# Transposing x0 on VectorE and taking the gram matmuls in pairs on two row halves, in a three-layer interaction kernel

## The chip, the cores and the metric

The kernel runs on one core of a Trainium2 chip. The metric is the device time of one execution in microseconds. The kernel is written engine by engine: each of TensorE, VectorE, ScalarE, GpSimd and the DMA-issuing SyncE (SP) has its own list of instructions in program order, and they meet only at semaphores.

## The reference

Forty embedding rows of 16 numbers are looked up for each of 512 batch rows; with them as x0, three layers of a compressed interaction network and a small perceptron follow:

```python
B, M, D = (512, 40, 16)
DIMS = [128, 128, 128]
x = x0                     # x0: (512, 40, 16), gathered from 40 tables
for k in (k0, k1, k2):     # k0: (128,40,40), k1 and k2: (128,128,40)
    x = jnp.einsum('bhd,bmd,ohm->bod', x, x0, k)
    outputs.append(jnp.sum(x, axis=-1))
z = jnp.concatenate(outputs, axis=1)
h = jnp.concatenate([z, dense_ctx], axis=1)
h = jnp.maximum(h @ W_top1 + b_top1, 0.0)
h = jnp.maximum(h @ W_top2 + b_top2, 0.0)
y = h @ W_top3
```

## The kernel before

The batch is cut into 16 groups (`G`) of 32 rows; a group's 32 x 16 = 512 pairs of batch row and d are the columns of its matrices. A group is cut again into 4 tiles (`DG`) of 8 batch rows, 128 columns each. The stages of neighbouring groups are interleaved, and one pass of the main loop over `g` runs:

- **Layer 2 of group g**: 40 banks (`NQ`), ten for each tile. A bank is three matmuls of 512 columns (hi x hi, hi x lo, lo x hi of a split f32 product), written to one of five PSUM banks `ps_y` in turn. A reader scales each bank with columns of `x0_g` and adds up: VectorE for the banks marked V (four multiply-adds, into `sums`), ScalarE for those marked S (four scaled copies, the first two S banks of a tile straight to `sums`, the others to `scaled`, which GpSimd adds). `OWNER` says which; a TensorE bank waits for the reader of the bank five before. At the seventh bank of a tile VectorE reduces the tile before (`reduce_x2`) to `x2_k`, the layer's output with (batch row, d) on partitions.
- **Layer 1 of group g+1**: seven products on VectorE (`product`, at banks `PROD_Q`), and for each a pair matmul five banks later, accumulated in `ps_x1`. Then ScalarE and VectorE split the result (`x1_high`, `x1_low`), and VectorE sums it over d (`z0_sum`, bank 38).
- **x0 for group g+1**: `x0_g` holds x0 with (batch row, d) on partitions. TensorE makes it by four f32 transposes of 40 x 128 into `ps_tail` (`x0_blocks`, at bank `X0B_Q`, mostly 8), ScalarE copies it out (`x0g_out`).
- **Grams**: layer 3 needs, for each batch row, x2 times x0 summed over d. One tile's gram is one f32 matmul, `x2_k` (128 x 128) against `blocks` (128 x 328), in which x0 lies block-diagonally, 8 batch rows x 41 columns (40 of x0 and one of ones). The result goes to `ps_tail`; ScalarE copies it to `gram` two banks later. `GRAM` lists at which bank of which group each tile's gram stands.
- **DMAs on SP's queue**, in program order: loads of shifted x0 rows for the products (`load_second`, `load_first`), `lay_blocks` (eight DMAs from `x0_g` into `blocks`), `scatter` and `replicate` (gathered rows into `x0_t`).

After half the groups (group 8, `TURN`) layer 3 of the first half runs between the banks (`layer3`, 40 matmuls of 256 columns), in group 9 its perceptron (`mlp1`, `mlp2`, `mlp3`); the second half's follow behind the last bank, after the gram of the last tile. `mlp1` begins with a product of 16 rows (`dense_sb`), all else in it has 128.

Of the kernel before, what the change touches and what calls it, by code (L numbers as in the profile page):

```python
# [6 lines left out]
P = 128  # L7
GB = 32
G = B // GB
# [17 lines left out]
READERS = ("SVSVSVSVSV", "SVSSVSSVSV")  # L27
OWNER = "".join(READERS[j % 2] for j in range(DG))
# [9 lines left out]

SLOTS = 4
# [22 lines left out]
X0B_Q = [12 if g == TURN + 1 else 8 for g in range(G)]  # L62
GRAM = [((3, DG * g - 2), (13, DG * g - 1), (23, DG * g), (34, DG * g + 1)) for g in range(G)]
GRAM[0] = ((23, 0), (34, 1))
GRAM[TURN] = ((3, HT - 2), (10, HT - 1))
GRAM[TURN + 1] = ((1, HT), (4, HT + 1), (7, HT + 2), (16, HT + 3), (23, HT + 4), (34, HT + 5))
LAYER3_Q, LAYER3_STEPS = 13, 27
# [9 lines left out]
GW = KB * GM  # L77
# [9 lines left out]
def build(nc, ids, base, table, dense_t, k0a, k0b, k1, k2, w1, w1d, b1, w2, b2, w3, ident_in, mask_in, select_in, out):  # L87
    with ExitStack() as ctx:
# [17 lines left out]
        mask = sb("mask", [P, KB])  # L106
        dense_sb = sb("dense_sb", [ND, B])
# [11 lines left out]
        x0_g = sb("x0_g", [P, GR * DG, M])  # L119
# [10 lines left out]
        y_sb = sb("y_sb", [1, B])  # L130
# [66 lines left out]

        block = ctx.enter_context(nc.Block())

        @block.sync  # L200
        def _(sp):
            def scatter(g):
                sp.wait_ge(gathered[g % 2], 16 * TG * (g // 2 + 1))
                sp.wait_ge(x0g_full, g - 1)
                sp.wait_ge(prod_ready, (g - 1) * NPAIR)
                for j in range(SH):
                    n = -(-(GB - j) // SH)
                    sp.dma_start(x0_runs[0:M, g % 2, j::SH, :],
                                 row_runs[j * M:(j + 1) * M, g % 2, 0:n, :]).then_inc(x0m_in, 16)
# [28 lines left out]
            def lay_blocks(g):  # L238
                sp.wait_ge(x0g_ready, g + 1)
# [5 lines left out]
                for i in range(KB):  # L245
                    own = slice(i * D, (i + 1) * D)
                    sp.dma_start(blocks[own, g % 2, :, i * GM:i * GM + M],
                                 x0_g[own, k0:k0 + DG, :]).then_inc(blocks_in[g % 2], 16)
# [17 lines left out]
            for g in range(G):  # L266
                if g + 1 < G:
                    for t in range(SLOTS, NPAIR):
                        load_second(g + 1, t)
                    lay_blocks(g + 1)  # L270
# [4 lines left out]
                if g + 2 < G:  # L275
# [4 lines left out]
                    for t in range(1, SLOTS):  # L280
                        load_second(g + 2, t)
                if g == TURN + 1:
# [5 lines left out]
        def _(pe):  # L288
# [13 lines left out]
            def pair_matmul(L, t):  # L302
                if t == 0 and L:
                    pe.wait_ge(x1l_ready, L)
                    pe.wait_ge(z0_ready, L)
                pe.wait_ge(prod_ready, L * NPAIR + t + 1)
# [21 lines left out]
            def gram_block(n, x0_groups):  # L328
                g, k = n // DG, n % DG
                pe.wait_ge(x2_ready, n + 1)  # L330
                pe.wait_ge(blocks_in[g % 2], 16 * KB * (g // 2 + 1))
                pe.wait_ge(x0g_ready, x0_groups)
                if n:
                    pe.wait_ge(gram_ready, n)
                pe.matmul(ps_tail[:, 0:GW], x2_k[:, n % X2R, :], blocks[:, g % 2, k, :],  # L335
                          start=True, stop=True).then_inc(gram_full, 1)

            def x0_blocks(g, grams):
                if g < 2:
                    pe.wait_ge(x0_copied, g + 1)  # L340
                else:
                    pe.wait_ge(x0m_in, 16 * SH * (g - 1))
                if g:
                    pe.wait_ge(x0g_ready, g)
                if grams:
                    pe.wait_ge(gram_ready, grams)
                for k in range(DG):
                    ins = pe.transpose(ps_tail[:, k * M:(k + 1) * M], x0_t[0:M, g % 2, k * P:(k + 1) * P], ident[0:M, 0:M])  # L348
# [55 lines left out]
            grams = 0  # L404
# [13 lines left out]
            x0_blocks(0, 0)  # L418
            for g in range(G):
                x0_groups = g + 1  # L420
                for q in range(NQ):
# [5 lines left out]
                    if g + 1 < G and q == X0B_Q[g]:  # L427
                        x0_blocks(g + 1, grams)
                        x0_groups = g + 2
                    for at, n in GRAM[g]:  # L430
                        if at == q:
                            gram_block(n, x0_groups)
                            grams = n + 1
# [13 lines left out]
            gram_block(NT - 2, G)  # L447
            for o in range(O1):
                if o == 1:
# [5 lines left out]
            gram_block(NT - 1, G)  # L455
# [20 lines left out]
        def _(dve):  # L476
# [14 lines left out]
            def reduce_x2(n):  # L491
# [3 lines left out]
                if n >= X2R:  # L495
                    dve.wait_ge(gram_full, n - X2R + 1)
# [23 lines left out]

            def x1_low(L):
# [9 lines left out]
            def k1_low(c):  # L531
# [9 lines left out]
                            mask[:].unsqueeze(1).to_broadcast([P, 2 * DG, KB])).then_inc(blocks_init, 1)  # L541
# [12 lines left out]
            for g in range(G):  # L554
                dve.wait_ge(x0g_ready, g + 1)
                for q in range(NQ):
# [4 lines left out]
                    if q % NB == REDUCE_Q and g * DG + q // NB > 0:  # L561
                        reduce_x2(g * DG + q // NB - 1)
                    if g + 1 < G and q == X1_LOW_Q:
# [15 lines left out]
        def _(act):  # L579
# [22 lines left out]
            def x0g_out(g):  # L602
                act.wait_ge(x0g_full, g + 1)
                if g >= GR:
                    act.wait_ge(mac_done, (g - GR + 1) * NV * MB)
                    act.wait_ge(scaled_ready, (g - GR + 1) * NS)
                    act.wait_ge(blocks_in[g % 2], 16 * KB * (g // 2 - 1))
                k0 = g % GR * DG
                act.activation(x0_g[:, k0:k0 + DG, :].rearrange("p k m -> p (k m)"), ps_tail[:, 0:DG * M],  # L609
# [18 lines left out]
            def gram_out(n):  # L628
                act.wait_ge(gram_full, n + 1)
                if n >= HT:  # L630
                    act.wait_ge(z2_full, n // HT)
                    act.wait_ge(z1_ready, n // HT)
                elif n == 0:
                    act.wait_ge(k1l_ready, CHUNKS)
                k = n % HT
                act.activation(gram[:, :, k * KB:(k + 1) * KB], ps_tail[:, 0:GW].rearrange("h (b m) -> h m b", m=GM),  # L636
# [185 lines left out]
```

## Time and profile before

| | us |
|---|---|
| median of 3 runs | 687.15 (686.4 to 688.61) |
| profiled execution | 686.53 |
| its span | 684.4 |
| TensorE busy | 661.9 |
| VectorE busy | 529.6 |
| GpSimd busy | 465.7 |
| ScalarE busy | 444.2 |

The span runs from the first to the last instruction of the profiled execution. A TensorE matmul's duration includes its way through the array, so durations of neighbours overlap; what one costs is read from starts. Busy shares are means over the whole span.

### The profile page before, as it was taken

Reading aid. Unit: us, or ns where it says so; the run is one execution under the profiler, and the core shown is the slowest. Engines: PE = TensorE matmul, PEld = TensorE weight load, DVE = VectorE, ACT = ScalarE, POOL = GpSimd, SP = SyncE. Lnnn points to the kernel's source line nnn. Section 1 sums busy time; section 2 is a strip of 40 time slices with the busy share of each in tenths; the row PEclk is TensorE's granted clock in tenths of the full one; section 3 lists DMA queues with packets and bytes.
Section 4 is the critical chain, followed back from the end, with each engine's and each line's share of the span. In section 5 each row is a group of like instructions: output and inputs, shape, how many; then the busy total and the mean of one; then the engine's idle time right before and its main releaser. Section 6 shows DMA issues by size and latency. Waiting matters only on the chain.

```text
span 684.4 us, 10304 instructions
## 1 busy us (share of the span) xinstructions
PE 661.9 (97%) x2644; PEld 486.8 (71%) x2644; DVE 529.6 (77%) x1376; ACT 444.2 (65%) x1537; POOL 465.7 (68%) x406
## 2 busy tenths in 40 slices
PE   0999999999999999999899999999999999999998
PEld 0576767677777777676677776777777776767776
DVE  2578988988888989898864567888889898989910
ACT  1285857777777778685743554777777786858811
POOL 6787877878687868686753465686868685536610
DMA  7132255332313121322213002223131222210000
GB/s 238 48 97 52 74 168 167 96 86 52 89 50 91 47 67 47 69 70 55 75 50 89 2 17 51 75 52 90 49 92 42 57 61 60 71 42 2 0 1 0
DMA packets 54897, 45.20 MB, mean 66 GB/s; under 512 B 35264, under 2 KB 37944, under 8 KB 54584
## 3 DMA queue, kind: packets, MB, share of 16 engines
q1 hardware_dynamic: 48659, 39.74, 21.0%
q0 software_dynamic: 5632, 1.33, 2.2%
q10 hardware_dynamic: 549, 3.48, 1.5%
q8 instruction: 21, 0.34, 0.2%
q14 instruction: 36, 0.29, 0.1%
HBM read 9.31 MB, written 0.00 MB: 14 GB/s over the span
## 4 chain that ended last, share of the span: by engine, by line
PE 96%; DMA 2%; DVE 1%; ACT 1%; issue 0%; ACTq 0%
PE ps_y L324 22%; PE ps_y L325 22%; PE ps_y L326 22%; PE ps_x L307 14%; PE ps_tail L335 5%; PE ps_z L355 5%; DMA gram<-k 2%; PE ps_y L408 1%; PE ps_tail L348 1%; PE ps_y L292 1%; PE ps_y L468 1%; PE ps_z L393 1%; PE ps_z L366 0%; PE ps_z L361 0%; DVE sums L488 0%; PE ps_z L400 0%
## 5 line engine op out<-in xcount | busy, mean ns | idle before, releaser
L488 DVE SCALAR_TENSOR_TENSOR sums<-ps_y,x_g,sums 128x128 f32<-128x128 f32 x1152 | 319.6, 346 | 105.0 <-PE ps_y L326 96.6
L760 POOL TENSOR_TENSOR sums<-sums,scaled 128x512 f32<-128x512 f32 x224 | 289.3, 1292 | 140.5 <-ACT scaled L594 127.3
L594 ACT ACTIVATE scaled<-ps_y,x_g 128x128 f32<-128x128 f32 x896 | 254.0, 387 | 105.4 <-PE ps_y L326 105.4
L324 PE MATMUL ps_y<-k_hi,x_hi 128*128 128x512 f32 x640 | 315.2, 493 | 1.0 <-DVE x_lo L523 1.0
L325 PE MATMUL ps_y<-k_lo,x_hi 128*128 128x512 f32 x640 | 253.6, 396 | 0.0
L326 PE MATMUL ps_y<-k_hi,x_lo 128*128 128x512 f32 x640 | 252.1, 394 | 0.0
L728 POOL DMA_INDIRECT rows_in<-table,idx x176 | 175.6, 997 | 43.9 <-issue 35.8
L594 ACT ACTIVATE sums<-ps_y,x_g 128x128 f32<-128x128 f32 x512 | 146.6, 372 | 77.7 <-PE ps_y L326 76.8
L324 PEld LDWEIGHTS ps_y<-k_hi,x_hi 128*128 128x128 f32 x640 | 120.2, 188 | 52.3 <-issue 20.5
L325 PEld LDWEIGHTS ps_y<-k_lo,x_hi 128*128 128x128 f32 x640 | 120.6, 188 | 48.3 <-issue 22.9
L326 PEld LDWEIGHTS ps_y<-k_hi,x_lo 128*128 128x128 f32 x640 | 120.5, 188 | 29.5
L497 DVE TENSOR_REDUCE x_k<-sums 128x128 f32<-128x1024 f32 x64 | 127.8, 1996 | 1.5 <-issue 1.5
L307 PE MATMUL ps_x<-prod,pairs 120*128 120x512 f32 x224 | 113.5, 591 | 0.0
L518 DVE TENSOR_TENSOR prod<-second,ps_z 120x512 f32<-120x512 f32 x91 | 62.3, 684 | 0.0
L307 PEld LDWEIGHTS ps_x<-prod,pairs 120*128 120x128 f32 x224 | 42.3, 189 | 11.9 <-issue 2.2
L335 PE MATMUL ps_tail<-blocks,x_k 128*128 128x328 f32 x128 | 45.9, 440 | 1.6 <-ACT x_g L609 1.6
L355 PE MATMUL ps_z<-gram,k_sb 128*128 128x256 f32 x160 | 39.2, 380 | 1.6 <-ACT gram L636 1.6
L355 PEld LDWEIGHTS ps_z<-gram,k_sb 128*128 128x128 f32 x160 | 30.1, 189 | 10.3 <-issue 5.9
L636 ACT ACTIVATE gram<-ps_tail 128x328 f32<-128x328 f32 x64 | 30.1, 471 | 4.3 <-PE ps_tail L335 4.3
L335 PEld LDWEIGHTS ps_tail<-blocks,x_k 128*128 128x128 f32 x128 | 23.8, 188 | 8.1 <-issue 2.3
L408 PE MATMUL ps_y<-pairs 120*128 120x512 f32 x8 | 6.5, 985 | 15.7 <-DMA gram<-k 15.7
L571 DVE TENSOR_SCALAR h_sb<-ps_y,b_sb 128x256 f32<-128x256 f32 x2 | 1.0, 484 | 22.0 <-PE ps_y L376 22.0
(69 smaller groups left out, 158.2 us busy)
## 6 DMA issues: line engine op xcount, KB each, us to landing
second<-x_t SPq DMA_DIRECT2D x108, 240.0 KB, 3.3
first<-x_t SPq DMA_DIRECT2D x45, 80.0 KB
rows_in<-table,idx POOLq DMA_INDIRECT x176, 2.4
gram<-k ACTq DMA_DIRECT2D x1, 2560.0 KB, 13.3
k_sb<-k SPq DMA_DIRECT2D x1, 2560.0 KB, 10.3
x_t<-x_t SPq DMA_DIRECT2D x28, 80.0 KB
blocks<-x_g SPq DMA_DIRECT2D x128, 10.0 KB
x_t<-rows_in SPq DMA_DIRECT2D x28, 27.5 KB
```

Of the source, the lines that this page charges most:

```text
L307: pe.matmul(ps_x1[:], pairs[:, t * H:(t + 1) * H], prod[:, t % PR, :], start=(t == 0), stop=(t == NPAIR - 1)).then_inc(pair_mm, 1)
L324: pe.matmul(y[:], hi, k1_hi[:, ks], start=True, stop=False)
L325: pe.matmul(y[:], hi, k1_lo[:, ks], start=False, stop=False)
L326: pe.matmul(y[:], lo, k1_hi[:, ks], start=False, stop=True).then_inc(full, 1)
L335: pe.matmul(ps_tail[:, 0:GW], x2_k[:, n % X2R, :], blocks[:, g % 2, k, :], start=True, stop=True).then_inc(gram_full, 1)
L355: ins = pe.matmul(ps_z[:, 0:HB], k2_sb[:, m * H:(m + 1) * H], gram[:, m, :], start=(m == 0), stop=(m == M - 1))
L488: dve.scalar_tensor_tensor(out=acc, in0=y, scalar=s, in1=acc, op0=ALU.mult, op1=ALU.add).then_inc(mac_done, 1)
L497: dve.tensor_reduce(x2_k[:, n % X2R, :], sums[:, n % NJ].rearrange("p s o -> p o s"), AX.X, ALU.add).then_inc(x2_ready, 1)
L518: dve.tensor_tensor(prod[:, t % PR, :], src, ps_z[0:ROWS, :] if L in IN_PSUM else first[:], ALU.mult).then_inc(prod_ready, 1)
L594: ins = act.activation(dst[:, i * H:(i + 1) * H], ps_y[q % YR][:, i * H:(i + 1) * H], ACT.Copy, scale=x0_g[:, g % GR * DG + j, n * MB + i: ...
L728: pool.indirect_dma_start(rows_in[0:n, g % 2, t * D:(t + 1) * D], None, table, bass.IndirectOffsetOnAxis(ap=idx[0:n, c:c + 1], axis=0)).th ...
L760: pool.tensor_tensor(dst, dst, scaled[:, add % SR, :], ALU.add).then_inc(pool_added, 1)
```

## The change

VectorE transposes x0 (`x0_turn`): for each next group eight instructions, each turning four 32 x 32 squares of `x0_t` into `x0_g`, at banks 20, 22, 24, 26, 28, 29, 30 and 31 (`X0G_Q`), among the products. TensorE's transposes and ScalarE's copy remain for the first group only. `x0_g` grows to 64 columns a tile, as two halves of 32 rows are turned; the last 24 are not used.

Grams are taken for two tiles at a time (`gram_pair`), at banks 2 and 12 of the next group. `blocks` now has 4 batch rows x 41 = 164 columns, the lower 64 partitions for batch rows 0 to 3 of a tile and the upper 64 for rows 4 to 7. Each tile is two matmuls of 64 rows x 164 columns, one on each half, into two PSUM banks: `ps_tail` and `ps_x1` (for the last pair a `ps_y` bank). So a pair also waits for `z0_sum`, the last reader of `ps_x1`, and the first pair matmul of a group for the copy of the grams. ScalarE copies each of the two banks with both tiles in one instruction, as many copies and elements as before.

VectorE has 17 banks of 40 (it had 18), 4, 4, 5 and 4 in the tiles. `lay_blocks` is issued behind the scatter, replicate and loads of the group after next. Layer 3 of the first half starts at bank 15 in 25 steps (was 13 and 27). `y_sb` and `dense_sb` share a tensor.

```diff
...
-READERS = ("SVSVSVSVSV", "SVSSVSSVSV")
-OWNER = "".join(READERS[j % 2] for j in range(DG))
+READERS = ("SVSSVSSVSV", "SVSSVSSVSV", "SVSVSVSVSV", "SVSSVSSVSV")
+OWNER = "".join(READERS)
...
+QUAD = 32
...
 TURN = HALF
-X0B_Q = [12 if g == TURN + 1 else 8 for g in range(G)]
-GRAM = [((3, DG * g - 2), (13, DG * g - 1), (23, DG * g), (34, DG * g + 1)) for g in range(G)]
-GRAM[0] = ((23, 0), (34, 1))
-GRAM[TURN] = ((3, HT - 2), (10, HT - 1))
-GRAM[TURN + 1] = ((1, HT), (4, HT + 1), (7, HT + 2), (16, HT + 3), (23, HT + 4), (34, HT + 5))
-LAYER3_Q, LAYER3_STEPS = 13, 27
+X0G_Q = (20, 22, 24, 26, 28, 29, 30, 31)
+GRAM = [((2, 2 * g - 2), (12, 2 * g - 1)) for g in range(G)]
+GRAM[0] = ()
+GRAM[TURN] = ((2, HT // 2 - 2), (10, HT // 2 - 1))
+GRAM[G - 1] = (*GRAM[G - 1], (33, NT // 2 - 2))
+LAYER3_Q, LAYER3_STEPS = 15, 25
...
 GM = M + 1
-GW = KB * GM
+XW = 2 * QUAD
+NQD = P // QUAD
+TURNS = 2 * NQD
+RB = KB // 2
+GW = RB * GM
...
         ident = sb("ident", [P, P])
-        mask = sb("mask", [P, KB])
-        dense_sb = sb("dense_sb", [ND, B])
+        mask = sb("mask", [P, RB])
+        dense_y = sb("dense_y", [2 * QUAD, B])
+        dense_sb, y_sb = dense_y[0:ND], dense_y[QUAD:QUAD + 1]
...
         x1_lo = sb("x1_lo", [H, XR, COLS], F32R)
-        x0_g = sb("x0_g", [P, GR * DG, M])
+        x0_g = sb("x0_g", [P, GR * DG, XW])
...
         h2_sb = sb("h2_sb", [P, O2, HB])
-        y_sb = sb("y_sb", [1, B])
...
+        def gram_banks(p):
+            return ps_tail, ps_h2[0] if p == NT // 2 - 1 else ps_x1
+
...
                 sp.wait_ge(gathered[g % 2], 16 * TG * (g // 2 + 1))
-                sp.wait_ge(x0g_full, g - 1)
+                if g == 2:
+                    sp.wait_ge(x0g_full, 1)
+                sp.wait_ge(x0g_ready, 1 + (g - 2) * TURNS)
...
             def lay_blocks(g):
-                sp.wait_ge(x0g_ready, g + 1)
+                sp.wait_ge(x0g_ready, 1 + g * TURNS)
...
                     own = slice(i * D, (i + 1) * D)
-                    sp.dma_start(blocks[own, g % 2, :, i * GM:i * GM + M],
-                                 x0_g[own, k0:k0 + DG, :]).then_inc(blocks_in[g % 2], 16)
+                    sp.dma_start(blocks[own, g % 2, :, i % RB * GM:i % RB * GM + M],
+                                 x0_g[own, k0:k0 + DG, 0:M]).then_inc(blocks_in[g % 2], 16)
...
                         load_second(g + 1, t)
-                    lay_blocks(g + 1)
...
                         load_second(g + 2, t)
+                if g + 1 < G:
+                    lay_blocks(g + 1)
...
                     pe.wait_ge(z0_ready, L)
+                    if L > 1:
+                        pe.wait_ge(gram_ready, (L - 1) * DG)
...
-            def gram_block(n, x0_groups):
-                g, k = n // DG, n % DG
-                pe.wait_ge(x2_ready, n + 1)
+            def gram_pair(p):
+                g = 2 * p // DG
+                pe.wait_ge(x2_ready, 2 * p + 2)
                 pe.wait_ge(blocks_in[g % 2], 16 * KB * (g // 2 + 1))
-                pe.wait_ge(x0g_ready, x0_groups)
-                if n:
-                    pe.wait_ge(gram_ready, n)
-                pe.matmul(ps_tail[:, 0:GW], x2_k[:, n % X2R, :], blocks[:, g % 2, k, :],
-                          start=True, stop=True).then_inc(gram_full, 1)
-
-            def x0_blocks(g, grams):
-                if g < 2:
-                    pe.wait_ge(x0_copied, g + 1)
-                else:
-                    pe.wait_ge(x0m_in, 16 * SH * (g - 1))
-                if g:
-                    pe.wait_ge(x0g_ready, g)
-                if grams:
-                    pe.wait_ge(gram_ready, grams)
+                pe.wait_ge(x0g_ready, 1)
+                pe.wait_ge(z0_ready, min(g + 2, G))
+                if p:
+                    pe.wait_ge(gram_ready, 2 * p)
+                for n in (2 * p, 2 * p + 1):
+                    own = slice(n % 2 * GW, (n % 2 + 1) * GW)
+                    for r, dst in enumerate(gram_banks(p)):
+                        rows = slice(r * P // 2, (r + 1) * P // 2)
+                        ins = pe.matmul(dst[:, own], x2_k[rows, n % X2R, :], blocks[rows, g % 2, n % DG, :],
+                                        start=True, stop=True)
+                        if n % 2:
+                            ins.then_inc(gram_full, 1)
+
+            def x0_blocks():
+                pe.wait_ge(x0_copied, 1)
                 for k in range(DG):
-                    ins = pe.transpose(ps_tail[:, k * M:(k + 1) * M], x0_t[0:M, g % 2, k * P:(k + 1) * P], ident[0:M, 0:M])
+                    ins = pe.transpose(ps_tail[:, k * M:(k + 1) * M], x0_t[0:M, 0, k * P:(k + 1) * P], ident[0:M, 0:M])
...
-            grams = 0
...
                 pair_matmul(0, t)
-            x0_blocks(0, 0)
+            x0_blocks()
             for g in range(G):
-                x0_groups = g + 1
...
                         pair_matmul(g + 1, PAIR_Q.index(q))
-                    if g + 1 < G and q == X0B_Q[g]:
-                        x0_blocks(g + 1, grams)
-                        x0_groups = g + 2
...
                         if at == q:
-                            gram_block(n, x0_groups)
-                            grams = n + 1
+                            gram_pair(n)
...
                             mlp3(0, O2)
-            gram_block(NT - 2, G)
             for o in range(O1):
-                if o == 1:
+                if o == 0:
+                    pe.wait_ge(gram_ready, NT - 2)
+                elif o == 1:
...
                 mlp1_z0(1, o, ps_h1[o][:, 0:HB])
-            gram_block(NT - 1, G)
+            gram_pair(NT // 2 - 1)
...
                 if n >= X2R:
-                    dve.wait_ge(gram_full, n - X2R + 1)
+                    dve.wait_ge(gram_full, (n - X2R) // 2 * 2 + 2)
...
+            def x0_turn(g, i):
+                half, i = i // NQD, i % NQD
+                if g == 1:
+                    dve.wait_ge(x0_copied, 2)
+                else:
+                    dve.wait_ge(x0m_in, 16 * SH * (g - 1))
+                    dve.wait_ge(x0r_in, 16 * SH * (g - 1))
+                if g >= GR:
+                    dve.wait_ge(mac_done, (g - GR + 1) * NV * MB)
+                    dve.wait_ge(scaled_ready, (g - GR + 1) * NS)
+                    dve.wait_ge(blocks_in[g % 2], 16 * KB * (g // 2 - 1))
+                k0 = g % GR * DG
+                rows = slice(half * QUAD, (half + 1) * QUAD)
+                src = x0_t[rows, g % 2, :].rearrange("m (k i c) -> m k i c", k=DG, c=QUAD)[:, :, i, :]
+                dst = x0_g[i * QUAD:(i + 1) * QUAD, k0:k0 + DG, half * QUAD:(half + 1) * QUAD]
+                dve.transpose(dst, src).then_inc(x0g_ready, 1)
+
...
             dve.tensor_copy(blocks[:].rearrange("p a j (b m) -> p (a j) b m", m=GM)[:, :, :, M],
-                            mask[:].unsqueeze(1).to_broadcast([P, 2 * DG, KB])).then_inc(blocks_init, 1)
+                            mask[:].unsqueeze(1).to_broadcast([P, 2 * DG, RB])).then_inc(blocks_init, 1)
...
             for g in range(G):
-                dve.wait_ge(x0g_ready, g + 1)
+                dve.wait_ge(x0g_ready, 1 + g * TURNS)
...
                         reduce_x2(g * DG + q // NB - 1)
+                    if g + 1 < G and q in X0G_Q:
+                        x0_turn(g + 1, X0G_Q.index(q))
...
-            def x0g_out(g):
-                act.wait_ge(x0g_full, g + 1)
-                if g >= GR:
-                    act.wait_ge(mac_done, (g - GR + 1) * NV * MB)
-                    act.wait_ge(scaled_ready, (g - GR + 1) * NS)
-                    act.wait_ge(blocks_in[g % 2], 16 * KB * (g // 2 - 1))
-                k0 = g % GR * DG
-                act.activation(x0_g[:, k0:k0 + DG, :].rearrange("p k m -> p (k m)"), ps_tail[:, 0:DG * M],
+            def x0g_out():
+                act.wait_ge(x0g_full, 1)
+                act.activation(x0_g[:, 0:DG, 0:M], ps_tail[:, 0:DG * M].rearrange("p (k m) -> p k m", k=DG),
...
-            def gram_out(n):
-                act.wait_ge(gram_full, n + 1)
-                if n >= HT:
-                    act.wait_ge(z2_full, n // HT)
-                    act.wait_ge(z1_ready, n // HT)
-                elif n == 0:
+            def gram_out(p):
+                act.wait_ge(gram_full, 2 * p + 2)
+                if p >= HT // 2:
+                    act.wait_ge(z2_full, 2 * p // HT)
+                    act.wait_ge(z1_ready, 2 * p // HT)
+                elif p == 0:
                     act.wait_ge(k1l_ready, CHUNKS)
-                k = n % HT
-                act.activation(gram[:, :, k * KB:(k + 1) * KB], ps_tail[:, 0:GW].rearrange("h (b m) -> h m b", m=GM),
-                               ACT.Copy).then_inc(gram_ready, 1)
+                k = 2 * p % HT
+                tiles = gram[:, :, k * KB:(k + 2) * KB].rearrange("h m (t r b) -> h r m t b", t=2, b=RB)
+                for r, src in enumerate(gram_banks(p)):
+                    act.activation(tiles[:, r], src[:, 0:2 * GW].rearrange("h (t b m) -> h m t b", t=2, m=GM),
+                                   ACT.Copy).then_inc(gram_ready, 1)
...
             x1_high(0)
-            x0g_out(0)
+            x0g_out()
...
             for g in range(G):
-                act.wait_ge(x0g_ready, g + 1)
+                act.wait_ge(x0g_ready, 1 + g * TURNS)
...
                         x0_out(1, ps_z)
-                    if g + 1 < G and q == X0B_Q[g] + 2:
-                        x0g_out(g + 1)
...
                         y_out(0)
-            gram_out(NT - 2)
-            gram_out(NT - 1)
+            gram_out(NT // 2 - 1)
...
         "select_in": select.reshape(ROWS, SELW),
-        "mask_in": np.repeat(np.eye(KB, dtype=np.float32), D, axis=0),
+        "mask_in": np.tile(np.repeat(np.eye(KB // 2, dtype=np.float32), D, axis=0), (2, 1)),
```

## Rows read from the trace of the kernel before

**Rows 1.** Engines on the page: busy time, share of the span, instructions.

```profile
PE 661.9 (97%) x2644; PEld 486.8 (71%) x2644; DVE 529.6 (77%) x1376; ACT 444.2 (65%) x1537; POOL 465.7 (68%) x406
```

**Rows 2.** Windows view, a late group: length, busy PE PEld DVE ACT POOL, clock.

```profile
488.75:525.57 36.82, 36.82 (x148) 26.98 (x147) 32.19 (x87) 27.00 (x96) 28.92 (x26) 1.00 0.26 66
```

**Rows 3.** TensorE's timeline in group 7: start, duration, line, operation.

```profile
302.44 0.71 PE L335 MATMUL ps_tail<-blocks,x_k 128*128 128x328 f32 x2
...
303.23 0.41 PE L325 MATMUL ps_y<-k_lo,x_hi 128*128 128x512 f32 x1
...
304.40 0.40 PE L324 MATMUL ps_y<-k_hi,x_hi 128*128 128x512 f32 x1
304.64 0.40 PE L325 MATMUL ps_y<-k_lo,x_hi 128*128 128x512 f32 x1
...
307.91 1.02 PE L307 MATMUL ps_x<-prod,pairs 120*128 120x512 f32 x2
...
310.16 1.02 PE L307 MATMUL ps_x<-prod,pairs 120*128 120x512 f32 x2
```

**Rows 4.** TensorE and its weight loads around four x0 transposes.

```profile
334.98 0.39 PE L326 MATMUL ps_y<-k_hi,x_lo 128*128 128x512 f32 x1
335.30 0.44 PE L348 MATMUL ps_tail<-ident,x_t 40*128 40x40 f32 x4
335.67 0.50 PE L324 MATMUL ps_y<-k_hi,x_hi 128*128 128x512 f32 x1
336.00 0.39 PE L325 MATMUL ps_y<-k_lo,x_hi 128*128 128x512 f32 x1
...
335.30 0.32 PEld L348 LDWEIGHTS ps_tail<-ident,x_t 40*128 40x128 f32 x4 [0.36 <-issue]
```

**Rows 5.** VectorE's timeline in group 7, while products are made.

```profile
309.09 1.14 DVE L488 SCALAR_TENSOR_TENSOR sums<-ps_y,x_g,sums 128x128 f32<-128x128 f32 x4
310.13 0.70 DVE L518 TENSOR_TENSOR prod<-second,ps_z 120x512 f32<-120x512 f32 x1
310.72 1.14 DVE L488 SCALAR_TENSOR_TENSOR sums<-ps_y,x_g,sums 128x128 f32<-128x128 f32 x4
...
316.38 1.97 DVE L497 TENSOR_REDUCE x_k<-sums 128x128 f32<-128x1024 f32 x1
```

**Rows 6.** VectorE's timeline at the end of group 7.

```profile
324.48 1.13 DVE L488 SCALAR_TENSOR_TENSOR sums<-ps_y,x_g,sums 128x128 f32<-128x128 f32 x4 [1.83 <-PE ps_y L326]
...
329.09 0.67 DVE L528 TENSOR_REDUCE z_sb<-ps_x 128x32 f32<-128x512 f32 x1
```

**Rows 7.** SyncE's queue: start, duration, line, DMAs issued.

```profile
274.93 5.59 SPq L247 DMA_DIRECT2D blocks<-x_g  x8
```

**Rows 8.** TensorE's timeline around the first dense layer, group 9.

```profile
387.07 0.40 PE L324 MATMUL ps_y<-k_hi,x_hi 128*128 128x512 f32 x1
...
387.85 0.69 PE L361 MATMUL ps_z<-dense_sb,w1d_sb 16*128 16x256 f32 x2
...
389.01 0.59 PE L371 MATMUL ps_z<-z_sb,w_sb 128*128 128x256 f32 x2
389.44 0.59 PE L376 MATMUL ps_z<-z_sb,w_sb 128*128 128x256 f32 x2
...
390.57 0.71 PE L335 MATMUL ps_tail<-blocks,x_k 128*128 128x328 f32 x2
```

**Rows 9.** TensorE's timeline in group 8: idle time before, and its releaser, in brackets.

```profile
338.96 0.79 PE L335 MATMUL ps_tail<-blocks,x_k 128*128 128x328 f32 x2 [1.63 <-ACT x_g L609]
...
342.82 0.67 PE L355 MATMUL ps_z<-gram,k_sb 128*128 128x256 f32 x2 [0.95 <-ACT gram L636]
```

**Rows 10.** TensorE's timeline at the tail.

```profile
655.00 0.82 PE L335 MATMUL ps_tail<-blocks,x_k 128*128 128x328 f32 x2
656.45 0.89 PE L355 MATMUL ps_z<-gram,k_sb 128*128 128x256 f32 x3 [0.62 <-ACT gram L636]
```

**Rows 11.** ScalarE's timeline at the tail.

```profile
655.86 0.44 ACT L636 ACTIVATE gram<-ps_tail 128x328 f32<-128x328 f32 x1 [4.32 <-PE ps_tail L335]
```


## Prediction

> **What bounds the kernel now.** The page's first part comes first: TensorE is busy for 97% of the span [rows 1]. That alone does not say that it sets the pace, so one period of the pipeline is looked at next, by the windows view: one group of 32 batch rows takes 36.82 us, TensorE is busy in all of it, VectorE in 32.19, ScalarE in 27.00, GpSimd in 28.92, at a granted clock of 1.00, the 2.4 GHz level [rows 2]. The timeline of TensorE then has to account for 36.82 us without a wait. From the first matmul of a bank at 304.40 to the pair matmul at 307.91 lie five banks: 3.51 us, 0.702 a bank [rows 3]. From one pair matmul at 307.91 to the next at 310.16 lie two banks and one pair matmul, so that one costs 2.25 - 1.404 = 0.85. A gram starts at 302.44, and the second matmul of the bank behind it at 303.23; without a gram first and second are 304.64 - 304.40 = 0.24 apart, so the gram costs 0.79 - 0.24 = 0.55 (0.555 where I multiply). The four x0 transposes: 334.98 to 336.00 is 1.02; less a third of a bank (0.234) and the 0.24 between first and second, 0.55 remains [rows 4]. A group thus adds up to 40 x 0.702 + 7 x 0.85 + 4 x 0.555 + 0.55 = 36.8 us, which is the period. TensorE is the bound, back to back, and what comes off its queue comes off the span, until VectorE (4.6 us of room in a group) is in its way.
>
> **The transposes leave TensorE.** `x0_blocks` runs 16 times and will run once: 15 x 0.55 = 8.25 us less. With it go 15 `x0g_out` copies of ScalarE, which has 9.8 us of room in a group anyway.
>
> **They come to VectorE**, eight 32-row transposes of 128 elements a partition for each group. No such instruction is in this trace. From below: the multiply-adds, 128 elements each, follow one another at (310.13 - 309.09)/4 = 0.26 us; from above: the 512-element product takes 310.72 - 310.13 = 0.59 [rows 5]. In elements it is the former, so I take 0.26, 2.1 us a group, and keep 0.59 (4.7 us) for the range. One V bank less takes off 4 x 0.26 = 1.04. VectorE then stands at 32.19 - 1.04 + 2.1 = 33.2 us, or 35.9 at the dear end. The new TensorE period will be some 36.2 (36.8 - 0.55 and what the grams change, below): 3 us of room, or nearly none. In place, the transposes sit at banks 20 to 31, where VectorE has gaps: 1.83 us idle ahead of its work at 324.48 [rows 6]. Between banks 20 and 29 five pair matmuls stretch TensorE's ten banks to 7.02 + 4.25 = 11.3 us; VectorE has there 5 banks at 1.04, four products at 0.59, one reduction at 1.97 [rows 5] and six transposes at 0.26: 11.1. Behind a transpose queue the multiply-adds, for which TensorE's five bank buffers wait; these hold 3.5 us. Cost at the end: nothing, covered by that room.
>
> **One bank more for ScalarE**, at most 27.00/22 = 1.2 us, and **one add more for GpSimd**, at most 28.92/14 = 2.1 us: 28.2 and 31.0 in a period of 36. Hidden; without that cover they would cost those amounts a group.
>
> **The blocks are laid last.** The eight DMAs of `lay_blocks` hold SP's queue for 5.6 us [rows 7]. They move behind scatter, replicate and the loads of the group after next, which start earlier by this, and they now wait for the last transpose at bank 31 and end about bank 40. What is queued behind them on SP is `load_second(g+2, 4)`, which waits for a product at bank 15 of the next group. The grams that read these blocks stand at bank 2 two groups on. I cost it at nothing; the cover is the 15 banks, some 12 us, between the last transpose and that product's load, and without it up to 5.6 us a group would stand before the products. GpSimd's first gather of a group waits for an earlier group's scatter, which comes sooner, not later.
>
> **Grams in pairs, two row tiles.** Before, two tiles cost 2 x 0.555 = 1.11 us: four instructions (each f32 matmul is two) of 328 columns, so 0.139 for 164 columns. Now a pair is eight instructions of 164 columns on half the rows, between full-height banks. Two things have to be priced.
>
> First, changing between full height and part of it. The trace has this at the first dense layer: a 16-row product sits between full ones. From the bank at 387.07 to the gram at 390.57 are 3.50 us, two banks (1.404) and eight matmuls; by (389.44 - 389.01)/2 = 0.215 these are 1.72, so 0.38 is lost over entering and leaving [rows 8]. The transposes (40 rows) bound it from above by their whole 0.55. Loads of weights are no new bound: four took 0.32 us [rows 4], eight are 0.64. The Trainium skill says the same against this change: a change of tiling mode drains TensorE ("TensorEngine Tiling (Array Packing)", Tiling Modes); the 0.38 agrees in kind.
>
> Second, overlap of the halves, which no row shows. Written order is upper half twice (its two instructions), lower half twice, and again for the second tile. With nothing overlapping, 8 x 0.139 + 0.38 = 1.49 us a pair. If a half can run beside the other but instructions begin in order, the second of the upper runs with the first of the lower, and so on: five steps, 5 x 0.139 + 0.38 = 1.07. If everything overlaps, four steps: 0.94. I take five, because the order of the queue forbids four and different rows and banks of PSUM leave nothing to contend for: -0.04 a pair, 31 pairs in the loop, -1.2 us (four steps: -5.4; eight: +11.8). The Trainium skill has different tiles execute weight loads and matmuls in parallel (same page, Tiling Modes), which no row here tests; by a full factor of two the sum would be the one for four steps.
>
> **A new wait at bank 2.** A pair now also fills `ps_x1`, so it waits for `z0_sum` of the group. That ended at 329.09 + 0.67 = 329.76, 5.5 us after the end of bank 34 (VectorE resumed at 324.48) [rows 6]; TensorE needs 8 x 0.702 = 5.6 us from there to the end of bank 2 now that the gram at bank 34 is gone. The slack is 0.1, and behind a waiting pair stand all banks. I take 0.05 a group: +0.7; bounds 0 and 0.3 a group (+4).
>
> **Stalls at the turn.** In group 8 a gram waited 1.63 us for the x0 copy of ScalarE, and layer 3 then 0.95 for a gram [rows 9]. The first has no copy to wait for any more. What is late next is layer 3, moved to bank 15, behind two copies of ScalarE from bank 12; I leave 0.3. Together -2.3.
>
> **The tail.** From the last gram at 655.00 to layer 3 at 656.45 [rows 10] the pair adds three more steps of 0.139 less one overlapped (0.2) and one more copy (0.44, [rows 11]): +0.6.
>
> **Sum**, against the profiled execution's own 686.53 us (span 684.4): -8.25 - 1.2 + 0.7 - 2.3 + 0.6 = -10.45, 676.1. The median of the runs is 687.15, 0.6 above the profiled one; I say 676.3.
>
> **Rivals.**
> - The overlap is complete, or switching is cheaper than 0.38: four steps, 686.5 - 8.25 - 5.4 + 0.7 - 2.3 + 0.6 = 671.9. For it: the halves share no rows. Against: two instructions of one half follow each other in order.
> - The halves do not overlap at all: 1.49 a pair, 686.5 - 8.25 + 11.8 + 0.7 - 2.3 + 0.8 = 689.3, so the transposes' gain is eaten by the grams. For it: no row shows two matmuls side by side.
> - Slower: each change of half inside a pair drains the array as a change of height does. At half of 0.38 for each of three changes a pair is 1.49 + 0.57 = 2.06, 31 x 0.95 = +29.5, 707. It decides from 1.48 us a pair: there the grams take back all that the rest gives (9.25 us) and 2.1 more. Against: same height throughout the pair.
> - VectorE becomes the bound: at 0.59 a transpose 35.9 us of work in a period of 36 leaves no room for its waits, perhaps 0.3 us a group more, about 681; it would need 0.70 a transpose (32.19 - 1.04 + 5.6 = 36.8) to eat all.
>
> **How the numbers follow.** Forecast (five steps) 0.50, own range 672 to 681 by 0 to 4 us at bank 2 and 0.38 to 0.55 of switching; four steps 0.20; no overlap 0.14; drains inside the pair 0.10; VectorE 0.06. Measurement here tells 0.3%, 2.1 us, from no change. Faster: the first two and most of the last, 0.74. No overlap falls on the edge, between same (0.11) and slower, which with the drains is 0.15. The range runs from 669.5, a little under four steps, to 689.5, so that it takes in no overlap and leaves the drains and a deeper gain out.
>
> **What would show it.** One period near 36.2 us with TensorE busy throughout; no transposes on TensorE after the start; bank-to-bank time across a pair 1.07 us longer than without (0.94, 1.49, 2.06 by the rivals); transposes on VectorE near 0.26 us and VectorE near 33 us a group; no wait of a gram at the turn. Wrong it would be if banks wait for VectorE in every group, or if the pair's price is not near 1.07.

## The result, and the profile after

The change makes the kernel faster, by less than half of what was forecast: 682.43 us median (681.66 to 682.81) against 686.77 before, ratio 0.9931, interval 0.9910 to 0.9953. Forecast were 676.3 us and a ratio near 0.984. The mean granted clock of TensorE was 0.995 to 0.997 in the four runs of the changed kernel and 1.000 in the profiled execution of before; that matters below.

The page's engines and one period of the pipeline by the windows view (length; busy time of PE, PEld, DVE, ACT, POOL; clock), kernel after; they answer to [rows 1, 2]:

```profile
PE 652.2 (96%) x2712; PEld 474.6 (70%) x2712; DVE 550.6 (81%) x1432; ACT 454.2 (67%) x1586; POOL 488.0 (72%) x422
```

```profile
482.17:518.79 36.62, 36.19 (x152) 26.12 (x151) 33.76 (x90) 27.60 (x99) 30.20 (x27) 1.00 0.26 67
```

The period went from 36.82 to 36.62, not to 36.2, and TensorE is now idle in it. TensorE's timeline around the pair at bank 2 shows both halves of the matter:

```profile
502.65 0.40 PE L339 MATMUL ps_y<-k_hi,x_lo 128*128 128x512 f32 x1
503.48 0.50 PE L337 MATMUL ps_y<-k_hi,x_hi 128*128 128x512 f32 x1 [0.43 <-DVE sums L496]
503.81 0.40 PE L338 MATMUL ps_y<-k_lo,x_hi 128*128 128x512 f32 x1
504.05 0.40 PE L339 MATMUL ps_y<-k_hi,x_lo 128*128 128x512 f32 x1
504.38 0.40 PE L353 MATMUL ps_tail<-blocks,x_k 64*128 64x164 f32 x1
504.38 0.40 PE L353 MATMUL ps_x<-blocks,x_k 64*128 64x164 f32 x1
504.62 0.30 PE L353 MATMUL ps_tail<-blocks,x_k 64*128 64x164 f32 x1
504.63 0.30 PE L353 MATMUL ps_x<-blocks,x_k 64*128 64x164 f32 x1
504.76 0.30 PE L353 MATMUL ps_tail<-blocks,x_k 64*128 64x164 f32 x1
504.77 0.30 PE L353 MATMUL ps_x<-blocks,x_k 64*128 64x164 f32 x1
504.90 0.30 PE L353 MATMUL ps_tail<-blocks,x_k 64*128 64x164 f32 x1
504.90 0.30 PE L353 MATMUL ps_x<-blocks,x_k 64*128 64x164 f32 x1
505.13 0.50 PE L337 MATMUL ps_y<-k_hi,x_hi 128*128 128x512 f32 x1
505.48 0.40 PE L338 MATMUL ps_y<-k_lo,x_hi 128*128 128x512 f32 x1
```

The eight instructions of a pair run as four steps, upper and lower half starting within 0.01 us of each other. From 504.05 to 505.48 are 1.43 us; less 0.23 and 0.24 as in [rows 3], a pair costs 0.96, not 1.07. And bank 2 starts 0.83 us after the matmul before it, in place of 0.23: it waits for VectorE to free the PSUM bank that bank 37 of the group before had filled. The waits view sums this (the idle time alone, without restarting; who, waited for whom, us in total, times, longest):

```profile
PE ps_y L337 <- DVE sums L496: 5.8, 14, 0.6
```

Without the wait the period would be 36.82 - 0.55 - 2 x 0.15 = 35.97, the transposes and the pairs' saving taken off; it is 36.62, so each of the 14 waits costs 0.65, with the slower restart behind it. VectorE's timeline in that group shows why: from 481.74 on it is busy without a gap until 506. Its turns (L544):

```profile
484.99 0.29 DVE L544 STREAM_TRANSPOSE x_g<-x_t 32x128 f32<-32x128 f32 x1
485.22 1.07 DVE L496 SCALAR_TENSOR_TENSOR sums<-ps_y,x_g,sums 128x128 f32<-128x128 f32 x4
...
497.21 1.13 DVE L496 SCALAR_TENSOR_TENSOR sums<-ps_y,x_g,sums 128x128 f32<-128x128 f32 x4
498.37 0.30 DVE L544 STREAM_TRANSPOSE x_g<-x_t 32x128 f32<-32x128 f32 x1
498.71 1.13 DVE L496 SCALAR_TENSOR_TENSOR sums<-ps_y,x_g,sums 128x128 f32<-128x128 f32 x4
...
503.34 0.68 DVE L553 TENSOR_REDUCE z_sb<-ps_x 128x32 f32<-128x512 f32 x1
503.93 2.15 DVE L496 SCALAR_TENSOR_TENSOR sums<-ps_y,x_g,sums 128x128 f32<-128x128 f32 x8
506.84 1.13 DVE L496 SCALAR_TENSOR_TENSOR sums<-ps_y,x_g,sums 128x128 f32<-128x128 f32 x4 [0.75 <-PE ps_y L339]
```

A turn holds VectorE for 498.71 - 498.37 = 0.34 us, and four multiply-adds with a turn behind them take 498.37 - 497.21 = 1.16 in place of 1.04 [rows 5]: 0.12 of overlap with the neighbour is lost. A single turn costs some 0.45; only the first of the group, at 484.99, costs about half of that.

At the end of the run the saving shrinks once more. The last bank's last matmul starts at 642.91 (650.00 before): 7.1 us gained. Layer 3 starts at 651.90 (656.45 before, [rows 10]): 4.55 gained, which is the span's 684.4 - 679.9 = 4.5. TensorE's timeline and the windows (fifth busy figure POOL, then the clock) at the tail, kernel after:

```profile
645.03 1.56 PE L374 MATMUL ps_y<-dense_y,w1d_sb 16*128 16x256 f32 x6 [1.10 <-DVE sums L496]
646.52 0.70 PE L379 MATMUL ps_x<-z_sb,w_sb 128*128 128x256 f32 x2
647.05 2.57 PE L379 MATMUL ps_y<-z_sb,w_sb 128*128 128x256 f32 x6
649.55 0.64 PE L353 MATMUL ps_tail<-blocks,x_k 64*128 64x164 f32 x1
...
651.90 17.50 PE L368 MATMUL ps_z<-gram,k_sb 128*128 128x256 f32 x80 [1.00 <-ACT gram L660]
```

```profile
644.00:647.00 3.00, 1.97 (x8) 1.49 (x9) 1.75 (x5) 0.43 (x2) 2.00 (x2) 1.00 0.00 0
647.00:650.00 3.00, 3.00 (x11) 2.02 (x12) 1.12 (x1) 0.00 (x0) 0.00 (x0) 0.54 0.00 0
650.00:652.00 2.00, 1.00 (x9) 0.73 (x8) 0.00 (x0) 0.99 (x3) 0.00 (x0) 0.84 0.00 0
```

TensorE waited 1.10 us, and from 647 its clock is close to the 1.2 GHz level. VectorE's last reduction ended at 646.23 + 1.90 = 648.13, but TensorE was still at the products of the first dense layer (L379) at that clock, and the pair began only at 649.55.

The ledger: transposes -8.25, pairs 31 x -0.15 = -4.65, the two waits of group 8 [rows 9] -2.6 (neither is there after), waits for VectorE 14 x 0.65 = +9.1; that makes -6.4 up to the last bank, where -7.1 is measured. The tail gives back 2.5.

### The profile page after: what moved, and what is told of

It reads as the page before. It is cut to its first block, busy times and chain, and to the rows that moved or that the text cites. A ratio compares the mean times of both kernels' runs of the same rounds, so it can differ in the third digit from the quotient of the medians.

```text
span 679.9 us, 10682 instructions
## 1 busy us (share of the span) xinstructions
PE 652.2 (96%) x2712; PEld 474.6 (70%) x2712; DVE 550.6 (81%) x1432; ACT 454.2 (67%) x1586; POOL 488.0 (72%) x422
## 4 chain that ended last, share of the span: by engine, by line
PE 40%; DVE 18%; POOL 13%; DMA 9%; issue 8%; ACT 7%; SPq 4%; ACTq 0%; DVEq 0%; POOLq 0%
DVE sums L496 9%; PE ps_y L337 9%; POOL sums L781 9%; PE ps_y L339 8%; PE ps_y L338 8%; PE ps_z L368 5%; DVE x_k L505 5%; ACT scaled L621 5%; POOL rows_in L749 5%; DMA rows_in<-table,idx 3%; DMA x_t<-rows_in 3%; PE ps_tail L353 2%; SPq L218 2%; PE ps_x L320 2%; DMA gram<-k 2%
## 5 line engine op out<-in xcount | busy, mean ns | idle before, releaser
L781 POOL TENSOR_TENSOR sums<-sums,scaled 128x512 f32<-128x512 f32 x240 | 310.1, 1292 | 111.5 <-ACT scaled L621 94.0
L496 DVE SCALAR_TENSOR_TENSOR sums<-ps_y,x_g,sums 128x128 f32<-128x128 f32 x1088 | 301.7, 341 | 72.4 <-PE ps_y L339 60.8
L621 ACT ACTIVATE scaled<-ps_y,x_g 128x128 f32<-128x128 f32 x960 | 266.5, 412 | 86.0 <-PE ps_y L339 85.6
L337 PE MATMUL ps_y<-k_hi,x_hi 128*128 128x512 f32 x640 | 302.8, 473 | 7.1 <-DVE sums L496 5.8
L544 DVE STREAM_TRANSPOSE x_g<-x_t 32x128 f32<-32x128 f32 x120 | 36.1, 301 | 3.3
L353 PEld LDWEIGHTS ps_tail<-blocks,x_k 64*128 64x128 f32 x128 | 18.8, 190 | 11.9 <-issue 11.9
L353 PE MATMUL ps_tail<-blocks,x_k 64*128 64x164 f32 x128 | 26.8, 330 | 0.0
L353 PE MATMUL ps_x<-blocks,x_k 64*128 64x164 f32 x124 | 25.4, 325 | 0.0
```

The costliest lines, as they stand in the source:

```text
L337: pe.matmul(y[:], hi, k1_hi[:, ks], start=True, stop=False)
L353: ins = pe.matmul(dst[:, own], x2_k[rows, n % X2R, :], blocks[rows, g % 2, n % DG, :], start=True, stop=True)
L496: dve.scalar_tensor_tensor(out=acc, in0=y, scalar=s, in1=acc, op0=ALU.mult, op1=ALU.add).then_inc(mac_done, 1)
L621: ins = act.activation(dst[:, i * H:(i + 1) * H], ps_y[q % YR][:, i * H:(i + 1) * H], ACT.Copy, scale=x0_g[:, g % GR * DG + j, n * MB + i: ...
L781: pool.tensor_tensor(dst, dst, scaled[:, add % SR, :], ALU.add).then_inc(pool_added, 1)
```

## The experiments

**Theory**: crowding. The turns cost 0.45 each, and VectorE's backlog between banks 20 and 39 outgrows the five PSUM banks, though it has idle time elsewhere in the group. **Rivals**: VectorE has too much work in all; or bank 2 waits because of the pair that stands there. Ratios are to the kernel before, run beside.

**Turns early.**

```diff
-X0G_Q = (20, 22, 24, 26, 28, 29, 30, 31)
+X0G_LATE = (20, 22, 24, 26, 28, 29, 30, 31)
+X0G_Q = [X0G_LATE if g == 0 else (0, 2, 3, 5, 6, 8, 10, 12) for g in range(G)]
```

> The eight turns of a group stand at banks 0, 2, 3, 5, 6, 8, 10 and 12 in place of 20 to 31 (group 0 keeps the old places). Crowding theory: VectorE has room in a period (33.76 us busy of 36.62) but not between banks 20 and 39, where turns, products, reductions, x1_low and z0_sum crowd; the five PSUM banks run out and TensorE waits 0.65 us at bank 2 of 14 groups. Then the wait goes, the period falls from 36.62 to about 35.97 and the time from 682.4 to about 673.5. Rival, too much work in all: VectorE's work sets the period wherever it stands, 682 within 1. Rival, the pair at bank 2 itself (its change of height, its wait for z0_sum): unchanged as well, 682 within 1.

Measured: 683.81 us, ratio 0.9962 (0.9946 to 0.9979). The number lies far from the theory's 673.5 and near the rivals' 682. But the wait moved with the turns: it is at bank 12 now, and the pairs at bank 12 of two groups are 476.71 - 440.06 = 36.65 us apart, while VectorE idles late in the group:

```profile
475.82 0.50 PE L338 MATMUL ps_y<-k_hi,x_hi 128*128 128x512 f32 x1 [0.33 <-DVE sums L497]
...
476.71 0.40 PE L354 MATMUL ps_tail<-blocks,x_k 64*128 64x164 f32 x1
```

```profile
496.23 1.13 DVE L497 SCALAR_TENSOR_TENSOR sums<-ps_y,x_g,sums 128x128 f32<-128x128 f32 x4 [0.50 <-PE ps_y L340]
499.19 1.13 DVE L497 SCALAR_TENSOR_TENSOR sums<-ps_y,x_g,sums 128x128 f32<-128x128 f32 x4 [1.83 <-PE ps_y L340]
```

So the wait follows the turns, and work in all is not the bound, as there is idle time; eight turns within 13 banks are a crowd as well. A pair stands at bank 12 too, so the pair as a cause is left to the next two runs. The runs also split by the clock: 680.7 to 681.9 at a mean of 1.000, 685.2 to 686.2 at 0.993.

**x0 back on TensorE**, the rest of the change kept (`x0_blocks` and `x0g_out` for every group as before).

```diff
-X0G_Q = (20, 22, 24, 26, 28, 29, 30, 31)
+X0B_Q = 8
...
+                    if g + 1 < G and q == X0B_Q:
+                        x0_blocks(g + 1, pairs_done)
```

> The transposes of x0 go back to TensorE (bank 8) and their copy to ScalarE (bank 10); the pairs, the 17 V banks and the late blocks stay. Crowding theory: no wait for VectorE at bank 2; the period is the old 36.82 less the pairs' 2 x 0.15 = 36.5, and the time some 683 to 685, for the group-8 stall may come back. Rival, the pair at bank 2 itself: the wait of 0.65 stays, period 37.2, about 693.

Measured: 688.09 us, ratio 1.003 (1.0017 to 1.0043), outside both ranges. The waits view lists no wait for VectorE inside the loop, which speaks against the pair as its cause; but the pair at bank 12 now waited for ScalarE's copy of x0 (it ended at 444.53, the pair began at 444.74, 0.58 after the matmul before it in place of 0.33). The period was 481.63 - 444.74 = 36.89, so the time says nothing on the price of the pairs. With `X0B_Q = 16` the copy comes behind the pair:

> The transposes of x0 on TensorE at bank 16 and their copy on ScalarE at bank 18, so that no pair waits for the copy; pairs, 17 V banks and late blocks stay. If a pair costs 0.96 in place of 1.11, the period is 36.82 - 0.30 = 36.5, no wait for VectorE, 4.5 us less than before in the loop and up to 3 given back at the tail: 682 to 685. If a pair costs what two grams did, 686 to 689.

Measured: 681.17 us, ratio 0.9929 (0.9907 to 0.9951), just under the range, and the waits view lists no wait in the loop, with pairs at both places: the pair is not the cause. The period is 504.75 - 468.12 = 36.63, 0.19 under that of before. The pairs give 2 x 0.15, and some 0.1 is lost at bank 2, whose weights still wait for VectorE's reader of bank 37, though there is no turn in the loop:

```profile
502.69 1.11 DVE L509 SCALAR_TENSOR_TENSOR sums<-ps_y,x_g,sums 128x128 f32<-128x128 f32 x4
503.85 0.19 PEld L337 LDWEIGHTS ps_y<-k_hi,x_hi 128*128 128x128 f32 x1 [0.31 <-DVE sums L509]
```

So some 0.1 of the 0.65 a group is there without the turns. The pairs, with the two waits of group 8 that are gone here as well, give about as much as the whole change does: what the transposes saved TensorE (8.25), the waits took back (9.1).

**18 V banks.**

```diff
-READERS = ("SVSSVSSVSV", "SVSSVSSVSV", "SVSVSVSVSV", "SVSSVSSVSV")
+READERS = ("SVSVSVSVSV", "SVSSVSSVSV", "SVSVSVSVSV", "SVSSVSSVSV")
```

> VectorE reads 18 banks, 5, 4, 5 and 4 in the tiles, the turns stay at 20 to 31. Crowding theory: the added 1.04 us falls into banks 0 to 9, where VectorE has idle time (0.75 + 0.32 + 1.38 us in banks 0 to 15 of the traced group), so the time stays at 682 within 1.5. Rival, too much work in all: 1.04 us more in each of 14 groups, about 697.

Measured: 685.04 us, ratio 0.998 (0.9967 to 0.9993), above the theory's range and far below the rival's 697. Bank 2 still waits, and its starts are 505.45 - 468.58 = 36.87 us apart: 1.04 us more work a group made the period 0.25 longer. Most of it went into idle time, so a fixed total of work is refuted; but not all of it did, as the theory had said. Taking the 18th V bank away is worth some 2.6 us of the change.

**Turns in two batches.**

```diff
-X0G_Q = (20, 22, 24, 26, 28, 29, 30, 31)
+X0G_Q = {8: range(0, 4), 32: range(4, 8)}
...
-                        x0_turn(g + 1, X0G_Q.index(q))
+                        for i in X0G_Q[q]:
+                            x0_turn(g + 1, i)
```

> The eight turns stand in two batches of four, at banks 8 and 32, where VectorE was seen idle. In the trace a single turn takes 0.33 us and keeps the instruction before it from overlapping (0.12 more), 0.45 in all; a turn behind a turn saves the 0.12, so a group's turns cost 2.9 in place of 3.6. Crowding theory: no stretch of the group now holds more VectorE work than five banks of buffer cover, the wait of 0.65 us a group goes, period 35.97, some 672 to 676 with the tail as it is. Rival, five buffers do not cover a batch (1.46 us at once): waits at banks 13 or 37, period 36.6, 682 or more.

Measured: 675.17 us, ratio 0.9835 (0.9811 to 0.9859). The wait is gone but for the 0.1 that is there without turns, and pairs at bank 12 are 505.79 - 469.73 = 36.06 us apart, 0.56 less than in the change. A batch of four takes 1.30 us:

```profile
490.40 1.30 DVE L544 STREAM_TRANSPOSE x_g<-x_t 32x128 f32<-32x128 f32 x4
492.20 1.13 DVE L496 SCALAR_TENSOR_TENSOR sums<-ps_y,x_g,sums 128x128 f32<-128x128 f32 x4 [0.50 <-PE ps_y L339]
```

Two things changed here, the work (0.7 us less a group by the expectation's count) and the place. Each alone:

```diff
+X0G_Q = {22: range(0, 4), 28: range(4, 8)}     # batches, crowded place
...
+X0G_Q = (3, 6, 9, 21, 25, 29, 31, 33)          # singles, spread
```

> The two batches of four turns stand at banks 22 and 28, in the crowded stretch, so that VectorE's work is as small as in the batched turns (2.9 us a group) and only the place is bad. If the place decides, TensorE waits for VectorE in most groups again and the time is 679 to 684. If the work saved by batching (0.7 us a group) decides, 674 to 677.

> Single turns at banks 3, 6, 9, 21, 25, 29, 31 and 33: as much work as in the change (3.6 us a group), spread by the room of each tile (three, none, three and two). If the place decides, no wait and 674 to 677. If the work decides, the wait stays and so does 682.

Measured: batches in the crowd 676.64 us, ratio 0.9855 (0.9839 to 0.9872), two waits left in the run; singles spread 674.09, ratio 0.9832 (0.9803 to 0.9861), one. The periods, from pair to pair at bank 2, tell the two apart. Spread singles reach the batched version's, 499.38 - 463.30 = 36.08: a better place is enough by itself. Batches in the crowd stay at 500.76 - 464.50 = 36.26, since bank 34, which waits for the reader behind the batch at bank 28, loses 0.19 (its first two starts come 0.33 apart in place of 0.23 and 0.24), too little at a time for the waits view to list. Less work in the crowded place thus takes 0.36 of the 0.56 away, not all of it. That the place alone decides was wrong all the same.

**Blocks ahead of the scatter**, as before the change: `lay_blocks(g + 1)` back in front of `scatter(g + 2)`.

> The change with the eight block DMAs issued ahead of scatter and replicate, as before it, so that SP waits for the last turn at bank 31 before it scatters. If the order on SP's queue was worth nothing, 682.4 within 1.5. If the late order carries part of the gain, the products of the group after next come late, TensorE waits at its pair matmuls, and the time is 684 or more.

Measured: 715.87 us, ratio 1.0435 (1.0413 to 1.0456). With the last turn at bank 31, SP scatters after it, and the products come too late. The profile names ScalarE's readers, which stand behind its wait for the DMA of the first product rows (up to 14.9 us); TensorE's longest wait is 13.3 us:

```profile
PE ps_y L336 <- ACT scaled L620: 29.6, 13, 13.3
```

So the late order of the blocks is what the late turns need; it is no saving by itself.

**Halves outer**: the loop over the halves outside that over the tiles.

```diff
-                for n in (2 * p, 2 * p + 1):
-                    for r, dst in enumerate(gram_banks(p)):
+                for r, dst in enumerate(gram_banks(p)):
+                    for n in (2 * p, 2 * p + 1):
```

> The four matmuls of a pair are written upper, upper, lower, lower (both tiles of one half first). If matmuls on the two halves overlap only as far as program order lets them, this gives seven steps in place of four, a pair of 0.96 + 3 x 0.139 = 1.38 and, with TensorE given room by its waits for VectorE, 682 to 694. If the two halves run apart in any order, a pair stays at 0.96 and the time at 682.4 within 1.5.

Measured: 682.37 us, ratio 0.9935 (0.9914 to 0.9956), and the same four steps: 504.07 and 504.09, 504.32 and 504.33, 504.46 and 504.47, 504.60 and 504.61. The written order of the halves does not matter.

**The tail.** First a filler, a matmul whose result nobody reads, and later another order of the work.

```diff
+                    pe.matmul(ps_z[:], pairs[:, 0:H], pairs[:, 0:COLS], start=True, stop=True)
                     pe.wait_ge(mac_done, G * NV * MB)
```

> One 512-column f32 matmul into an unused bank is added at the tail, where TensorE waits for VectorE's last multiply-adds. Clock theory: TensorE's granted clock fell to 0.54 from 647 to 650 us because of that wait, the dense products and the last pair ran at the lower level, and layer 3 started about 2 us late; kept busy, the clock stays at 1.00, about 680.4. Rival: VectorE's last reduction sets the start of layer 3 anyway, 682.4 or up to 0.9 more.

Measured: 680.96 us, ratio 0.991 (0.9893 to 0.9927), an interval that overlaps the change's. Mean clock 1.000 in two runs (679.3 and 680.3), 0.997 in two (681.6 and 682.0), the profiled one among these. So the clock is worth some 2 us, but the filler does not hold it: in the profiled execution TensorE was busy for 2.96 of the 3 us from 644 to 647, with no wait listed, and the clock (third figure from the end) fell all the same:

```profile
647.00:650.00 3.00, 3.00 (x8) 2.21 (x8) 1.44 (x1) 0.00 (x0) 0.00 (x0) 0.51 0.00 0
```

The clock theory, that the wait makes the clock fall, fails here. The order was changed next:

```diff
-GRAM[G - 1] = (*GRAM[G - 1], (33, NT // 2 - 2))
...
+            gram_pair(NT // 2 - 2)
...
-            for o in range(O1):
+            for o in range(2):
                 mlp1_z0(1, o, ps_h1[o][:, 0:HB])
             gram_pair(NT // 2 - 1)
+            for o in range(2, O1):
+                mlp1_z0(1, o, ps_h1[o][:, 0:HB])
```

> As the batched turns, and the pair before the last stands behind the last bank in place of bank 33, with half of the z0 products behind the last pair. Clock theory of the tail: TensorE has work behind the last bank and keeps the clock at 1.00 as before the change, and 0.96 us leaves the loop: 2 to 4 us faster than the batched turns alone and a mean clock of 1.000. Rival: the drop of the clock at the tail has another cause, the mean stays at 0.993 to 0.997 and the gain is at most 1 us.

> The batched turns with the late pair at the tail, one 512-column f32 matmul into an unused bank behind that pair, and three of the four z0 products ahead of the last pair. If TensorE's wait of 0.91 us behind that pair is what lets the clock fall (0.57 from 638 to 642 us), the clock keeps 1.000 and the time falls from 672.6 to 670 to 671.5. If not, it stays at 672 to 673.5.

Measured: batched turns with this tail 672.59 us, ratio 0.9796 (0.9775 to 0.9816), the clock still 0.997 in all four runs and 0.57 from 638 to 642 us, behind a wait of 0.91 us; the clock expectation failed, the gain of 2.6 us came. With the filler behind the late pair and three z0 products ahead of the last one: 672.17 us, ratio 0.979 (0.9774 to 0.9806), the clock 1.000 in all four runs and the wait behind the late pair gone:

```profile
636.00:638.00 2.00, 2.00 (x8) 1.16 (x7) 0.64 (x4) 0.55 (x2) 1.75 (x2) 1.00 0.00 0
638.00:640.00 2.00, 2.00 (x10) 1.30 (x8) 1.89 (x1) 0.00 (x0) 0.00 (x0) 1.00 0.00 0
```

The clock was held, but by the medians only 0.4 us came of it, within the intervals, where the expectation had 1.1 or more. In the profiled executions the late pair to layer 3 takes 641.92 - 634.87 = 7.05 us, against 642.46 - 634.43 = 8.03 without the filler, so the tail itself gained 1.0; half of that is lost in this pair of executions at the start of the run, where TensorE waited 16.4 us for a load in place of 15.9. Filler and order changed together, so which of them held the clock is not shown. This is the fastest version run, 14 us ahead of the kernel before.

## Why the prediction was wrong

The direction held, the size did not: 10.5 us forecast against the profiled execution, 4.9 measured (686.53 to 681.66). Both signs that the prediction named for being wrong came: a bank waits for VectorE in nearly every group, and a pair does not cost 1.07.

- **VectorE's turns: the step that failed.** They were taken at 0.26 us from the multiply-adds and costed at nothing at the end; they cost some 0.45, and most of the +9.1 us at bank 2: about 14 x 0.56 = 7.8, by the periods of the change and of the batched version. The prediction's own count for banks 20 to 29 was the right tool: 5 x 1.04 + 4 x 0.59 + 1.97 + 6 x 0.26 = 11.1 against 11.3. With 0.45 it is 12.2, 0.9 over, and behind that stand two more turns, `x1_low`, a reduction and `z0_sum`: VectorE is not free again until 506, and the 3.5 us that the five banks hold are used up at bank 2. The upper bound of 0.59 had been kept for the range, and the rival that VectorE becomes the bound got 0.06; it is what happened within the crowded stretch, at a lower price than was thought to be needed (0.70), since that price was worked out from the mean over a group, in which VectorE has room even now (33.76 of 36.62). The Trainium skill has VectorE's transpose of 128 x 128 bf16 at 311 ns ("VectorE: DVE Perf Modes", The three transpose paths); the 300 ns of a turn's record here, for 32 x 128 f32, are close to it and above the 0.26 that was taken.
- **Transposes off TensorE, -8.25**: the period's arithmetic bears it out (36.06 in the batched version: 35.97 and the 0.1 at bank 2).
- **Pairs, -1.2**: -4.65. Switching was priced rightly, 0.96 - 4 x 0.139 = 0.40 against 0.38; the order of the queue was thought to cost a fifth step and does not. The four-step rival was right on this step. The Trainium skill has different tiles execute in parallel ("TensorEngine Tiling (Array Packing)", Tiling Modes); the starts 0.00 to 0.01 us apart agree.
- **The new wait at bank 2, +0.7**: not for `z0_sum`; the pair starts 0.1 us later than a bank would, which is the switch. What waits at bank 2 is the bank itself, for VectorE's reader of bank 37, which the prediction did not look at: some 0.1 a group (14 x 0.1 = 1.4) even without turns, and the rest with them.
- **Group 8, -2.3**: right, both waits went.
- **ScalarE and GpSimd hidden**: right; TensorE's waits name ScalarE's readers once in the run, with 0.2 us, and GpSimd never.
- **Blocks last, nothing**: right for the change, but as a condition of it, not as an edit of no weight: undone, it costs 33 us.
- **The tail, +0.6**: 2.5. With the clock at 1.00 (turns early, profiled execution) layer 3 started 650.85 - 643.50 = 7.35 us after the last bank's last matmul, 0.9 more than the 6.45 of before; the other 1.6 in the changed kernel is, by that comparison, the clock.

Two errors of opposite sign, the pairs (-3.4) and the waits for VectorE (+9.1), make most of the difference, and the clock at the tail adds to it.

## What to carry to other kernels

When work moves to an engine with room on average, count its backlog in the crowded stretch against the buffers that the bound engine has, with the dear price of an unmeasured instruction, not the likely one. A wait that follows moved work to its new place is that work's; a better spread is then the cure, and less work a partial one. A waits view leaves small delays out: compare the periods as well.

## What the runs showed of the hardware

- Two row halves of TensorE ran f32 matmuls of 64 x 164 fully side by side, four steps of 0.14 us for eight instructions, whichever order they were written in; entering and leaving that mode cost 0.40 us.
- A VectorE turn of 32 x 128 f32 is 0.30 us by its record, some 0.45 between other instructions, 1.30 for four in a row.
- TensorE's clock fell to 0.50 in the tails of several versions, for some 3 us (the change) to some 7 (batched turns); runs with the fall were some 2 us longer with the filler and up to 5 with the early turns. A wait ahead of it neither suffices nor is needed: behind the same 1.1 us of wait the clock stayed at 1.00 in the profiled executions of the early turns and the spread singles, and with the filler it fell without a listed wait. What settles it stays open.
